# Attention block of an adaLN layer: projection matmuls and norm maxima in another order

## The diff under test

The 3 projection tiles of a block are spread over its 16 double steps by tables. In the first three blocks of a pair (`MID_MM`) the first tile's 8 matmuls go 4 into double step 1 and 2 each into steps 3 and 4; the second tile starts at step 5 where it started at 3, the third at step 10 where it started at 9. In the last block of a pair (`LAST_MM`) the first tile stays whole in step 1, the second starts at step 4 and the third at 8. VectorE evicts the first tile of a middle block later, and takes the maximum of the tile left over from the block before ahead of that eviction. The steps of other work are dealt out anew: 259 of the 305 fall into the first 28 blocks, where it was 266.

```diff
-    YB = [(1, 1, 1, 3, 2, 2, 0) if b % NQS < NQS - 1 else (1, 1, 1, 2, 1, 1, 1) for b in range(NB - NQS)] + [(1, 2, 2, 2, 2, 2, 1)] * NQS
+    YB = ([(1, 1, 1, 2, 2, 2, 1) if b % NQS < NQS - 1 else (1, 1, 1, 1, 1, 1, 1) for b in range(NB - NQS)]
+          + [(1, 2, 1, 2, 2, 2, 2)] * NQS)
+    MID_MM = ((0, 4, 0, 2, 2, 0, 0, 0, 0, 0, 0, 0, 0, 0, 0, 0),
+              (0, 0, 0, 0, 0, 2, 1, 2, 1, 2, 0, 0, 0, 0, 0, 0),
+              (0, 0, 0, 0, 0, 0, 0, 0, 0, 0, 2, 1, 1, 2, 1, 1))
+    MID_NORM = {2: (-1,), 7: (0,), 12: (1,)}
+    LAST_MM = ((0, 8, 0, 0, 0, 0, 0, 0, 0, 0, 0, 0, 0, 0, 0, 0),
+               (0, 0, 0, 0, 2, 2, 2, 2, 0, 0, 0, 0, 0, 0, 0, 0),
+               (0, 0, 0, 0, 0, 0, 0, 0, 2, 3, 3, 0, 0, 0, 0, 0))
+    LAST_NORM = {2: (-1,), 5: (0,), 9: (1,), 12: (2,)}
@@ VectorE, one block
             work(y[0])
-            if tiles:
+            if tiles and qs >= 1:
+                norm_max(t - 1)
+            if tiles and last:
                 evict_tile(t)
             work(y[1])
-            if tiles and qs >= 1:
-                norm_max(t - 1)
             if b >= 1:
                 reciprocals(b - 1)
             work(y[2])
-            if tiles:
+            if tiles and last:
                 norm_max(t)
...
+            elif tiles:
+                evict_tile(t)
+                work(y[3])
+                norm_max(t)
+                work(y[4])
+                evict_tile(t + 1)
+                if b >= 1:
+                    scale_block(b - 1)
+                work(y[5])
+                norm_max(t + 1)
+                work(y[6])
...
@@ TensorE, one block, double step j
-                if j == 1 and tiles:
-                    project(t, 0, KC)
...
                 if tiles:
...
+                    for u in range(3):
+                        lo, n = sum(MM[u][:j]), MM[u][j]
+                        if n:
+                            project(t + u, lo, lo + n)
+                    for u in NORM.get(j, ()):
+                        if t + u >= 12 * (pp + 1):
+                            norm(t + u)
```

More of the change, by code:

```diff
@@ L875, in prog_vector @@
             work(y[2])
-            if tiles:
+            if tiles and last:
                 norm_max(t)
-            if tiles and last:
+                work(y[3])
                 evict_tile(t + 1)
-                work(y[3])
+                work(y[4])
                 norm_max(t + 1)
                 scale_block(b - 1)
-                work(y[4])
+                work(y[5])
                 evict_tile(t + 2)
-                work(y[5])
+                work(y[6])
                 norm_max(t + 2)
@@ L888, in prog_vector @@
                 pair_product(pp + 1)
+            elif tiles:
+                evict_tile(t)
+                work(y[3])
+                norm_max(t)
+                work(y[4])
+                evict_tile(t + 1)
+                if b >= 1:
+                    scale_block(b - 1)
+                work(y[5])
+                norm_max(t + 1)
+                work(y[6])
             else:
                 work(y[3])
-                if tiles:
-                    evict_tile(t + 1)
                 work(y[4])
@@ L895, in prog_vector @@
                     scale_block(b - 1)
-                if tiles:
-                    norm_max(t + 1)
                 work(y[5])
@@ L903, in prog_vector @@
                     e.tensor_scalar(x_own[:, c, :], x_own[:, c, :], gabp[:, c:c + 1], None, ALU.add)
-            work(y[6])
+            if not tiles:
+                work(y[6])
         for _ in side:
@@ L1172, in prog_tensor @@
             t = 12 * (pp + 1) + 3 * qs
-            PB, PC = (((2, 2, 2, 2), (2, 2, 2, 2)) if last else ((1, 1, 2, 1, 1, 2), (1, 1, 2, 1, 1, 2)))
-            jc = 3 + len(PB)
+            MM = LAST_MM if last else MID_MM
+            NORM = LAST_NORM if last else MID_NORM
             for j in range(KT // 2):
```

## The computation

```python
# x: (4, 4096, 1024), 16 heads of 64, FFN width 2816
h = layernorm(x) * (1 + ca) + sa
q, k, v = split(h @ w_qkv)                        # per head
x = x + ga * (softmax(q * 64**-0.5 @ k.T) @ v @ w_proj + b_proj)
h = layernorm(x) * (1 + cb) + sb
# fp4_linear: both operands rounded blockwise (16) to a grid of 8 magnitudes
x = x + gb * fp4_linear(silu(fp4_linear(h, w_gate)) * fp4_linear(h, w_up), w_down)
```

## The kernel as it stood

| what | value |
|---|---|
| median of 3 runs | 2313.37 us (2310.91 to 2314.17) |
| the profiled execution | 2312.31 us |
| its span, slowest core | 2310.8 us |
| TensorE matmul busy | 1804.0 us, 78% |
| VectorE busy | 1603.1 us, 69% |
| ScalarE busy | 1380.3 us, 60% |
| exponentials (L572, 1024 of them) | 1064.3 us busy, 152.8 us idle before them |
| projection matmuls (L1086, 768 of them) | 233.2 us busy, 42.6 us idle before them |

### One profiled run, no edit

One profiled execution on the slowest core, in us unless ns is written; L12 is line 12 of the kernel. 1 busy time (PEld: TensorE's weight loads), 2 busy tenths in 40 slices (PEclk: granted clock), 3 DMA queues, 4 the chain that ended last, 5 costly groups with the idle time before them and its releaser, 6 DMA issues.

```text
span 2310.8 us, 31538 instructions; the slowest of 8 cores (2294.6 to 2310.8 us)
## 1 busy us (share of the span) xinstructions
PE 1804.0 (78%) x10416; PEld 626.1 (27%) x10416; DVE 1603.1 (69%) x1745; ACT 1380.3 (60%) x1472; POOL 57.7 (2%) x79
## 2 busy tenths in 40 slices
PE   1578878888888888888888885786687677777777
PEld 0233322222222222222222221232232233332333
DVE  3566557677666676666767667748588888888793
ACT  4444478888989998989898897865422111111200
POOL 0000010000000000000000010000000000000000
PEclk9799989999999999999999998999799998998989
DMA  9633254221311322222212145010232242333224
GB/s 273 140 107 78 51 174 156 70 83 61 92 55 54 82 60 74 79 65 61 65 61 83 61 107 173 29 42 22 70 108 93 91 139 99 110 127 109 91 91 137
DMA packets 124267, 215.10 MB, mean 93 GB/s; under 512 B 68304, under 2 KB 68432, under 8 KB 120528
## 3 DMA queue, kind: packets, MB, share of 16 engines
q1 hardware_dynamic: 93696, 149.12, 20.4%
q0 software_dynamic: 30128, 59.77, 9.6%
q10 hardware_dynamic: 288, 4.19, 0.6%
HBM read 186.98 MB, written 34.47 MB: 96 GB/s over the span
## 4 chain that ended last, share of the span: by engine, by line
PE 29%; DVE 19%; ACT 18%; DVEq 15%; issue 11%; DMA 6%; SPq 1%; ACTq 1%; POOL 0%; POOLq 0%
ACT pb L572 16%; PE s_ps L1138 6%; PE pv_ps L1156 5%; PE aux L1086 4%; PE sm_ps L1164 3%; PE gu_ps L1254 3%; DVEq L995 3%; DVE qt L997 2%; DVEq L959 2%; DVE hq L1013 2%; DMA xs<-x 2%; DVEq L711 2%; DMA wv<-wqkv 1%; PE pj_ps L1216 1%; PE pj_ps L1254 1%
## 5 line engine op out<-in xcount | busy, mean ns | idle before, releaser
L572 ACT ACTIVATE pb<-s_ps,negc 128x1024 bf16<-128x1024 f32 x1024 | 1064.3, 1113 | 152.8 <-PE s_ps L1140 145.6
L1138 PE MATMUL s_ps<-qb,kb 64*128 64x512 bf16 x1024 | 380.7, 386 | 142.0 <-ACT pb L572 130.6
L1140 PE MATMUL s_ps<-qb,kb 64*128 64x512 bf16 x1024 | 387.6, 393 | 0.0
L1156 PE MATMUL pv_ps<-pb,vb 128*64 128x512 bf16 x2048 | 326.4, 399 | 17.1 <-DVE so L837 16.4
L1086 PE MATMUL aux<-h,wqk 128*128 128x512 bf16 x768 | 233.2, 394 | 42.6 <-DVE nall L736 42.6
L611 ACT ACTIVATE qa<-qt 128x2048 bf16<-128x2048 f32 (+1 forms) x32 | 57.7, 1803 | 303.6 <-DVE qt L982 303.6
L1254 PE MATMUL pj_ps<-h2q,wgu 128*128 128x512 bf16 x704 | 180.4, 415 | 70.1 <-DVE hq L1013 69.8
L1254 PE MATMUL gu_ps<-h2q,wgu 128*128 128x512 bf16 x704 | 179.0, 413 | 49.4 <-DVE hq L1013 49.2
L1164 PE MATMUL sm_ps<-pb,ones 128*32 128x512 bf16 x2048 | 207.8, 396 | 0.0
L1276 PE MATMUL dn_ps<-hq,wd 128*128 128x512 bf16 x704 | 167.2, 398 | 42.1 <-DMA wd<-wq_dr 40.0
L1138 PEld LDWEIGHTS s_ps<-qb,kb 64*128 64x128 bf16 x1024 | 90.7, 93 | 397.9 <-issue 395.1
(11 more groups left out here) (131 smaller groups left out, 2099.0 us busy)
## 6 DMA issues: line engine op xcount, KB each, us to landing
wgu<-wq_dr SPq DMA_DIRECT2D x44, 1024.0 KB, 4.9
wd<-wq_dr SPq DMA_DIRECT2D x41, 512.0 KB, 4.5
xs<-x SPq DMA_DIRECT2D x8, 2048.0 KB, 11.4
wtile<-wmod POOLq DMA_DIRECT2D x16, 1024.0 KB, 5.5
wq_dr<-wout SPq DMA_DIRECT2D x32, 512.0 KB, 3.5
wtile<-wgate POOLq DMA_DIRECT2D x11, 1024.0 KB, 8.3
wtile<-wup POOLq DMA_DIRECT2D x11, 1024.0 KB, 6.5
wtile<-wdown POOLq DMA_DIRECT2D x10, 1024.0 KB, 7.1
```

Of the source, the lines that this page charges most:

```text
L572: e.activation(pbuf[G % NPB][:], s_ps[G % 2][:], AF.Exp, bias=negc[pp % 2][:], scale=0.125).then_inc(s_E, 1)
L1138: e.matmul(s_ps[G % 2][:, 0:512], kb[u][0:64, P * kt:P * (kt + 1)], qb[u][0:64, QS * qs:QS * (qs + 1)], start=True, stop=True, tile_positi ...
L1140: e.matmul(s_ps[G % 2][:, 512:1024], kb[u][64:128, P * kt:P * (kt + 1)], qb[u][64:128, QS * qs:QS * (qs + 1)], start=True, stop=True, tile ...
L1156: e.matmul(pv_ps[64 * hi:64 * hi + 64, :], vb[pp % 2][:, kt + u, 64 * hi:64 * hi + 64], pbuf[(G + u) % NPB][:, QS * hi:QS * (hi + 1)], sta ...
```

## Measured

The edit saved 1.2% of the run time.

The changed kernel takes 2288.77 us (median of 20 runs) beside 2316.33 us for the kernel before (20 runs): a ratio of 0.988, 95% interval 0.9868 to 0.9891. The profiled execution of the changed kernel has a span of 2286.8 us on its slowest core (2310.8 us before).

The account below looks back on a forecast made before the run. ScalarE's exponentials were taken to set the pace in attention, with only their idle time open to change. Gains of 18 + 28 us less 15 and 6 gave 25 us, taken as 31 us: 2282 us, range 2264 to 2300.

Parts of the forecast that it names:

- The waits for the maximum: Second tile's start, TensorE waiting on VectorE's late maximum over norms: 28.6 us of waits from 400 us on, nearly all 28 back.
- The split of the first tile: Double step 1 of 21 middle blocks: four matmuls instead of eight remove 0.84 us of ScalarE idle each, 18 us gained.
- The price of double steps with two matmuls: Projecting blocks: seven such steps per middle block instead of four, 13 us at most, perhaps 2 us in pairs' last blocks.
- The last pair's blocks: Blocks that project nothing: seven work steps move there, where VectorE is already late; 6 us more lost.
- the 6 us that the prediction added on top: Whole kernel: gain taken as 31 us instead of 25 us, as two-matmul steps likely hide part of their cost.
- The way to the other side: Waits for maxima only move to later tiles and the last pair's blocks lose 15 us more to VectorE's backlog: about 2320 us.

## Review

### Why the prediction was right, and which of its terms were not

**The outcome and its main cause.** The forecast was 2282 us, within 2264 to 2300; measured were 2288.77 us, a ratio of 0.988. The main cause is that TensorE no longer waits for the maximum over norms before it may start a block's second projection tile. The kernel before lost 32 us in 21 such waits on each core; the changed kernel loses none. With only the maximum taken sooner in the kernel before, the 28 projecting blocks took 1024.4 us in place of 1065.2 us: 40.8 us less, more than the whole change gained there (36.3 us).

**The waits for the maximum: right in mechanism, sized too small.** The prediction took back 28 us, the sum of TensorE's waits from 400 us on. The measured gain is 40.8 us. Some of the rest lies before 400 us, where the same waits go on (32 us in all). Some lies behind the waits: a middle block with one wait of 3.12 us took 39.80 us (722.17 - 682.37), and a middle block of the kernel with only the maximum sooner took 36.02 us (668.90 - 632.88), 3.78 us less. TensorE's clock is part of that. From the second projecting block to the last, TensorE stood at half its clock for 35.8 us before and for 0.0 us with only the maximum sooner (medians of the eight cores). How much time the lower clock cost was not taken apart.

**Either half of the change would have done most of it.** The second tile two double steps later, alone, left 7.2 us of the 32 us of waits, all of them in blocks that it does not alter, and took 24.2 us off the projecting blocks. The earlier maximum took 40.8 us off, and the last pair's blocks stayed (149.9 us, 148.7 before). In the change both act, so the second one to act finds no wait to remove and only its price is left.

**The split of the first tile: wrong in mechanism.** The prediction gave it 18 us: ScalarE's gap of 0.84 us behind double step 1 in each of 21 middle blocks, because with four of the tile's eight matmuls moved to steps 3 and 4, step 1 would be short enough. It is short enough, but the next double step then weighs twice and sums the norms, 2.28 us of TensorE work between two pairs of scores, and a gap of 0.87 us stands there instead. With the first tile whole again, gaps of 0.84 us behind step 1 and 0.37 us behind step 2 stood in its place, and the projecting blocks took 1035.9 us against 1028.9 us: the split is worth 7.0 us, the two more double steps with two projection matmuls that it makes included. The step that failed is to read a gap as the cost of the matmuls just ahead of it. When step 1 was long, ScalarE had already waited, so most of the double weighing behind it was hidden; with the long step shortened, it came into view.

**The price of double steps with two matmuls: not measured by itself.** The forecast was 15 us: 13 us for three more double steps with two projection matmuls in each middle block, and 2 us in the last blocks of the pairs. The changed kernel with the first tile whole takes 11.5 us more than the kernel before with only the maximum sooner (1035.9 against 1024.4 us), but it has only one more such step in a middle block, five in place of four. The two differ in the last blocks of the pairs and in where VectorE evicts and works, too, so the 11.5 us are no measure of the price. What the runs do show is split and price together, with whatever VectorE's new order costs: the prediction had a gain of 18 - 15 = 3 us, and the changed kernel's projecting blocks took 4.5 us longer than with only the maximum sooner.

**The last pair's blocks: right in direction, half the size.** The prediction counted 6 us for the seven steps of other work pushed there. Measured were 11.9 us (148.7 to 160.6 us). With the seven steps back it was 148.3 us, and the kernel took 2275.73 us, a ratio of 0.9838. The prediction read the long gap there, 16.08 us of ScalarE before the change, as VectorE being late with its work. In fact VectorE sat idle for 12.15 us ahead of it, waiting for the sums of the block before, whose gather stands behind the reload of x, 8 MB in the same queue. What the prediction missed is this queue. In the changed kernel one finished piece is stored behind the reload, and VectorE waited 11.3 to 24.1 us for that store before it could start the next wide piece. This wait ended 5.2 us later than the wait for the sums did before, as the reload landed later (2.1 us later in the kernel with the first tile whole, which has the same last blocks), and 6.0 us more of VectorE's work followed it before the next eviction. With the store issued ahead of the reload, 3.8 us of that work came out from behind the wait and 5.0 us came back; on the slowest core VectorE then waited 15.0 us for the sums instead. Why the reload lands later is open.

**The sum.** Measured: 40.8 us for the earlier maximum, less 4.5 us for the rest of the change in the projecting blocks (the split, the other tables, VectorE's order), less 11.9 us in the last pair's blocks, 24.4 us in the profiled executions, and 27.6 us by the medians (2316.33 - 2288.77). The terms as predicted, 28 + (18 - 15) - 6 = 25 us, are near this by luck: the first is 13 us too small, the second 7.5 us too large and the loss 6 us too small. For the 6 us that the prediction added on top, to make 31 us, because two-matmul steps might hide part of their cost, the runs give no ground: split and price together cost time on balance.

The way to the other side that the prediction named was half right: the waits for maxima did not move to the later tiles (none is left), but the last pair's blocks lost 11.9 us where it put 15 us.

### What to carry to other kernels

When one engine waits for a small result of another, ask first how much sooner the second engine can deliver it; here moving the one reduction ahead of an eviction brought the whole gain, and the matmuls' new order on top of it made the projecting blocks 4.5 us longer. A gap on the pacing engine can come from more than the step just ahead of it, so shortening that step may only move the gap to the next long step, as 0.84 us became 0.87 us here. When steps are dealt out anew, look at the stage that gets the remainder, and at what each of its stores and small gathers stands behind in its queue.

### What the runs showed of the hardware

**A short wait slowed TensorE after it.** In the kernel before, TensorE sat idle for 3.12 us before the projection matmul at 689.21 us. Windows of the core: after the length, the busy time of TensorE, its weight loads, VectorE, ScalarE and GpSimd, then the granted clock, the DMA engines' busy share and GB/s:

```profile
682.00:686.00 4.00, 3.88 (x36) 1.11 (x32) 3.73 (x6) 3.44 (x4) 0.88 (x1) 1.00 0.05 3
686.00:690.00 4.00, 0.88 (x9) 0.21 (x6) 3.71 (x7) 0.80 (x1) 0.00 (x0) 1.00 0.82 261
690.00:693.00 3.00, 3.00 (x15) 0.64 (x13) 0.60 (x2) 2.20 (x3) 0.00 (x0) 0.50 0.16 46
693.00:696.00 3.00, 2.97 (x24) 0.86 (x22) 1.52 (x2) 2.73 (x3) 0.00 (x0) 0.93 0.58 217
```

TensorE was busy for 3.88 us of the 4 us ahead of the wait and 0.88 us of the 4 us around it; then the clock was granted at 0.50 for 3 us, 1.2 GHz instead of 2.4 GHz, and was back soon after. In that stretch the four weighing matmuls took 1.07 us in place of 0.62 us, and ScalarE idled another 0.73 us. On every core all five waits of 3.0 to 3.1 us for a maximum were followed by such a stretch at 0.50, some of the waits of 1.7 us were, and none of the waits of 0.42 to 0.65 us. The Trainium skill, "TensorE: Matmul & The Clock Gate", section "What's actually happening", says that the clock is gated by how busy TensorE has lately been; this trace agrees, with a granted clock of 0.50 right behind the wait.

**A small transfer waits for a large one ahead of it.** In the changed kernel a store of 8 KB (`sscr<-ss`), issued at 1378.52 us behind the reload of x, let the gather that waits for its landing be issued only at 1388.87 us, 10.35 us later; the same pair of transfers with no reload ahead took 1.74 us (1425.33 to 1427.07). SyncE needed 23.09 us to issue the four parts of the reload and 13.67 us for the one store of a piece behind them, against 0.33 us for such a store issued ahead of the reload (1344.08 us in the run with the store first). The Trainium skill, "DMA: Bandwidth & Descriptors", section "Queues, rings and completion order", says that SyncE's transfers share one row of rings whose entries are taken in order; the 10.35 us agree with that.
